# A gated attention and feed-forward kernel: the first batch's load and weight sequence written anew, x of the first batch centred on ScalarE, FP4 values multiplied without their power of two, the last stage in three VectorE passes

## Chip, core and metric

The kernel runs on one NeuronCore of a Trainium2 chip. The time is the device time of one execution in microseconds. The kernel before took 1310.73 us (median of 3 runs, 1310.73 to 1311.33).

## What is computed

x has 16 batches of 512 tokens with 512 features, in float32. The reference, cut:

```python
xn = _layernorm(x)                                   # per token, over 512 features
state, action = xn @ Ws, xn @ Wa                     # rank 64
weights = softmax(causal(state @ action.T / 8))
s = (weights @ xn) @ Wo.T + bo
w_gu, w_down = _dequant_fp4(...), _dequant_fp4(...)  # 4-bit values times a float16 scale per 128 inputs
gate, up = xn @ w_gu.T                               # 2 x 1408 columns
y = (silu(gate) * up) @ w_down.T
y = y / sqrt(mean(y * y) + 1e-6)
out = x + s * silu(y)
```

## The kernel before

The tokens of a batch lie in four tiles of 128 (t, in some places n), the 512 features in four of 128 (k), and the 1408 inner columns in 11 tiles (i, or G = 11 b + i over the batches b). Every float32 operand is split into two float16 parts (hi and lo), so a product is two or three matmuls of 128x128 with 512 columns.

`gate(i, k)` and `up(i, k)` are two matmuls each into one of three PSUM banks (`ring`). The four-bit weights have a scale for each 128 inputs; so between k and k+1 the bank is multiplied by the ratio of two scales, by `gate_scale` (ScalarE) and `up_scale` (ScalarE or VectorE). Then come `gate_tanh` (ScalarE), `gate_product` and `hidden` (VectorE), `hidden_parts` (GpSimd; it makes h_hi and h_lo), and `down(i, k)`, two matmuls into `y`, scaled by `down_scale` between tiles. `aux_half(index, part)` does the attention's products, half a slot at a time, in the bank `aux`; `aux_read` takes them out: slot S or SA is state and action, V the product with Wo, E the scores, G the weighted sum.

Five engines run lists of calls that are written out by hand, one list for the first batch (`is_first`), one for batches 1 to 15, and one for what is left behind the last batch (`not work`). An engine goes through its list in order and waits at a semaphore where an input is missing, so all that stands behind a waiting call waits too. SyncE's list is the queue of nearly all transfers.

Before the first gated product there are these steps. x is loaded tile by tile (L259); VectorE takes the statistics (`bn`, `first_stats`), GpSimd the reciprocal root (`first_rstd`), VectorE normalises (`norm`, L1339) into `xq`, ScalarE writes the hi part (`x_high`, L918), VectorE the lo part (`x_low`), and SyncE turns the tile (`turn_x`, a transposing DMA). The FP4 words are loaded on ScalarE's queue (L908, L910), masked (`keep_words`) and made into float16 patterns by eight VectorE operations for each one or two columns (`chunk_values`). Such a pattern is the value times a power of two; `scale_values` (ScalarE, L925) multiplies it by 16384, and `turn_w(c)` turns column c into `w_all`. Wo, Ws and Wa are brought to a common size by a factor from the sum of their squares: `square_wsa`, `square_wo`, `weight_sums`, `weight_total`, `weight_scale`, then `wsa_parts`, `wo_scale`, `wo_high`, `wo_low`, `turn_wo`, and the constants in `attn_consts`.

Behind the last batch y is turned back by TensorE (`tokens_back`), and for each token tile there are a sum of squares (`square_y`), `rms` on GpSimd, a tanh (`tanh_y`), `half_y`, `gated_y` and the addition of x (`add_y`, on GpSimd for tiles 0 and 1, on VectorE for 2 and 3).

## Time and profile before

| | |
|---|---|
| median of 3 runs | 1310.73 us |
| the profiled execution's own time | 1311.55 us |
| its span, first to last instruction | 1309.7 us |
| TensorE matmuls busy | 1262.4 us, 5969 instructions |
| VectorE, ScalarE, GpSimd busy | 1104.3, 1000.4, 779.5 us |
| mean granted TensorE clock | 0.996 of 2.4 GHz |
| moved by DMA | 102.63 MB, mean 78 GB/s |

The profile is of one execution. Its span begins with the first instruction of the program on the core and leaves out what the device time has around it, 1.85 us here. An idle engine costs something only if what it waits for, or what waits for it, lies on the way to the end.

### The profile page before, as it was taken

Reading aid. Unit: us, or ns where it says so; the run is one execution under the profiler, and the core shown is the slowest. Engines: PE = TensorE matmul, PEld = TensorE weight load, DVE = VectorE, ACT = ScalarE, POOL = GpSimd, SP = SyncE. Lnnn points to the kernel's source line nnn. Section 1 sums busy time; section 2 is a strip of 40 time slices with the busy share of each in tenths; the row PEclk is TensorE's granted clock in tenths of the full one; section 3 lists DMA queues with packets and bytes.
Section 4 is the critical chain, followed back from the end, with each engine's and each line's share of the span. In section 5 each row is a group of like instructions: output and inputs, shape, how many; then the busy total and the mean of one; then the engine's idle time right before and its main releaser. Section 6 shows DMA issues by size and latency. Waiting matters only on the chain. (4 is left out here: it accounts for less than half of the span.)

```text
span 1309.7 us, 19079 instructions
## 1 busy us (share of the span) xinstructions
PE 1262.4 (96%) x5969; PEld 558.6 (43%) x5969; DVE 1104.3 (84%) x1862; ACT 1000.4 (76%) x1766; POOL 779.5 (60%) x1098
## 2 busy tenths in 40 slices
PE   1999999999999999999999999999999999999995
PEld 0344444444444444444444444444444444444442
DVE  6687888979889798888979889897988979888786
ACT  4896777868778687877868777786877868777785
POOL 3342856748476573856748476574847648475563
PEclk9999999999999999999999999999999999999998
DMA  9424142240524314142240434315152341424212
GB/s 208 82 55 101 41 131 48 55 115 19 129 47 95 83 28 129 37 129 48 64 113 19 120 48 110 68 37 128 29 129 47 76 102 27 113 47 104 47 47 81
DMA packets 227858, 102.63 MB, mean 78 GB/s; under 512 B 202015, under 2 KB 202538, under 8 KB 227758
## 3 DMA queue, kind: packets, MB, share of 16 engines
q1 hardware_dynamic: 224158, 100.34, 33.3%
q10 hardware_dynamic: 3600, 1.08, 0.5%
q8 instruction: 48, 0.79, 0.3%
q14 instruction: 52, 0.43, 0.1%
HBM read 36.24 MB, written 16.78 MB: 40 GB/s over the span
## 5 line engine op out<-in xcount | busy, mean ns | idle before, releaser
L466 PE MATMUL ring<-x,w_all 128*128 128x512 f16 x2816 | 736.6, 381 | 11.0 <-DMA x<-x_parts 5.9
L1478 DVE TENSOR_SCALAR ring<-ring,ratio 128x512 f32<-128x512 f32 x516 | 387.4, 754 | 111.0 <-PE ring L466 101.4
L970 ACT ACTIVATE ring<-ring,ratio 128x512 f32<-128x512 f32 x528 | 347.3, 660 | 91.1 <-PE ring L466 84.8
L466 PEld LDWEIGHTS ring<-x,w_all 128*128 128x128 f16 x2816 | 260.4, 98 | 361.5 <-ACT ring L970 48.7
L1001 ACT ACTIVATE y<-y,ratio_d 128x512 f32<-128x512 f32 x480 | 304.2, 662 | 31.9 <-PE y L489 31.1
L1903 POOL CAST h_hi<-h 128x512 f16<-128x512 f32 x175 | 118.6, 678 | 272.0 <-DVE h L1501 272.0
L488 PE MATMUL y<-h_hi,w_all 128*128 128x512 f16 x704 | 266.8, 379 | 0.5 <-DVE h_lo L1611 0.5
L489 PE MATMUL y<-h_lo,w_all 128*128 128x512 f16 x704 | 266.8, 379 | 0.0
L1905 POOL TENSOR_TENSOR h_lo<-h,h_hi 128x512 f16<-128x512 f32 x175 | 225.1, 1286 | 14.0
L553 PE MATMUL aux<-wo,x 128*128 128x512 f16 x768 | 186.2, 379 | 0.0
L1487 DVE SCALAR_TENSOR_TENSOR th<-th,ring 128x512 f32<-128x512 f32 x176 | 119.8, 681 | 37.3 <-ACT th L990 37.3
L1501 DVE SCALAR_TENSOR_TENSOR h<-ring,sc_h,th 128x512 f32<-128x512 f32 x176 | 130.9, 744 | 15.0 <-PE ring L466 10.9
L990 ACT ACTIVATE th<-ring,sc_tanh 128x512 f32<-128x512 f32 x176 | 121.0, 687 | 28.0 <-PE ring L466 26.0
L1512 DVE TENSOR_SCALAR y<-y,ratio_d 128x512 f32<-128x512 f32 x160 | 120.2, 752 | 2.1 <-PE y L489 1.6
L553 PEld LDWEIGHTS aux<-wo,x 128*128 128x128 f16 x768 | 74.6, 98 | 91.2 <-DVE a_lo L1454 4.1
L488 PEld LDWEIGHTS y<-h_hi,w_all 128*128 128x128 f16 x704 | 68.9, 98 | 82.8 <-DVE h_lo L1611 1.0
L489 PEld LDWEIGHTS y<-h_lo,w_all 128*128 128x128 f16 x704 | 68.9, 98 | 80.3
L1963 POOL TENSOR_TENSOR fin<-fin 128x512 f32<-128x512 f32 x60 | 76.0, 1267 | 43.9 <-DVE fin L1576 43.9
L553 PE MATMUL aux<-v_hi,pt 128*128 128x512 f16 x320 | 97.8, 379 | 0.0
L1024 ACT ACTIVATE v_hi<-aux 128x512 f16<-128x512 f32 x64 | 38.3, 598 | 76.1 <-PE aux L553 76.1
L1928 POOL COPY y_planes<-yt 128x512 uint16<-128x512 uint16 x60 | 36.9, 615 | 77.6 <-ACT yt L1005 68.7
L553 PE MATMUL aux<-v_lo,pt 128*128 128x512 f16 x160 | 60.6, 379 | 0.0
(136 smaller groups left out, 1294.8 us busy)
## 6 DMA issues: line engine op xcount, KB each, us to landing
xn<-in_L_attn_x_dram SPq DMA_DIRECT2D x16, 1024.0 KB, 5.9
out_dram<-fin SPq DMA_DIRECT2D x64, 256.0 KB, 2.4
fin<-in_L_attn_x_dram SPq DMA_DIRECT2D x60, 256.0 KB, 3.0
xn<-in_L_attn_x_dram SPq DMA_DIRECT2D x4, 256.0 KB, 3.4
att<-in_L_attn_Wo_dram SPq DMA_DIRECT2D x1, 1024.0 KB, 8.7
x<-x_parts SPq DMA_TRANSPOSE x64, 3.2
pt<-p_parts SPq DMA_TRANSPOSE x64, 2.8
y_turn<-y_planes SPq DMA_TRANSPOSE x60, 3.1
```

What stands on the lines that cost most here:

```text
L466: last = nc.tensor.matmul(bank[:, :], w_all[:, column, k, :], x16[:, parity, part, k % KT, :], start=(k % KT == 0 and part == 0), stop=(pa ...
L488: nc.tensor.matmul(y[k][:, :], w, h_hi[:, hs, :], start=(ii == 0), stop=False, skip_group_check=True)
L489: nc.tensor.matmul(y[k][:, :], w, h_lo[:, hs, :], start=False, stop=True, skip_group_check=True)\
L553: last = nc.tensor.matmul(aux[:, :], lhs, rhs, start=(m == 0), stop=(m == count - 1))
L970: nc.scalar.activation(bank[:, :], bank[:, :], ACT.Copy, scale=ratio[:, G % STEPS, k:k + 1])\
L990: nc.scalar.activation(th[:, G % 2, :], ring_of(2 * G)[:, :], ACT.Tanh, scale=sc_tanh[:, n:n + 1])\
L1001: nc.scalar.activation(y[k][:, :], y[k][:, :], ACT.Copy, scale=ratio_d[:, k, ii:ii + 1])\
L1478: nc.vector.tensor_scalar(bank[:, :], bank[:, :], ratio[:, n, k:k + 1], None, ALU.mult)\
L1487: nc.vector.scalar_tensor_tensor(th[:, G % 2, :], th[:, G % 2, :], 1.0, ring_of(2 * G)[:, :], ALU.add, ALU.mult).then_inc(gated_done, 1)
L1501: nc.vector.scalar_tensor_tensor(h32[:, G % 2, :], ring_of(2 * G + 1)[:, :], sc_h[:, n:n + 1], th[:, G % 2, :], ALU.mult, ALU.mult).then_i ...
L1512: nc.vector.tensor_scalar(y[k][:, :], y[k][:, :], ratio_d[:, k, ii:ii + 1], None, ALU.mult)\
L1905: nc.gpsimd.tensor_tensor(h_lo[:, s, :], h32[:, G % 2, :], h_hi[:, s, :], ALU.subtract).then_inc(hlo_done, 1)
```

## The change

It consists of five parts.

1. The first loads. ScalarE issues only the words of column 0 (gate, up and down); the words of all other columns go to SyncE, right behind x. Ws and Wa are issued by ScalarE behind its work on x (`load_scores`), Wo and the bias by SyncE behind the turns of x and of the first column (`load_wo`). ScalarE loads its table, with a tanh of 128x4, before it needs it.
2. In the first batch ScalarE computes mean - x (`center`) in place of `norm`, and the hi and the lo part multiply it by -1024 rstd, a factor that GpSimd makes in one more step (`minus_rstd`). The other batches stay as they are.
3. `scale_values` is gone. `turn_w` waits for `chunk_values` itself, and 16384 goes into the constants sc_tanh, sc_h and sc_y.
4. In the last stage all tiles go one way: `half_y` is y times attention, `gated_y` as before, `add_y` multiplies by r2s and adds x, all three on VectorE; GpSimd does `rms` for two tiles at a time (`rms_pair`), and has no addition left.
5. All lists are in another order.

```diff
@@ sync
-            for n, w in enumerate((Ws, Wa)):
+            for t in range(2):
                 for q in range(4):
-                    sp.dma_start(wsa32[32 * q:32 * q + 32, :, n * RANK:(n + 1) * RANK],
-                                 w.rearrange("(k w q) r -> q w k r", w=32, q=4)[q]).then_inc(d_wsa, 16)
-            sp.dma_start(att[:, :, :], Wo.rearrange("(t p) h -> p t h", p=P)).then_inc(d_wo, 16)
-            sp.dma_start(bias[:, :], bo.partition_broadcast(P)).then_inc(d_bo, 16)
+                    sp.dma_start(words_at(q, 1, STEPS, t), gu_words[q][:, t * STEPS + 1:(t + 1) * STEPS, :]).then_inc(d_gu, 16)
+            sp.dma_start(raw_words[:, :, 16:DWORDS], d_words[:, :, 16:DWORDS]).then_inc(d_down, 16)
+
+            def load_wo():
+                sp.dma_start(att[:, :, :], Wo.rearrange("(t p) h -> p t h", p=P)).then_inc(d_wo, 16)
+                sp.dma_start(bias[:, :], bo.partition_broadcast(P)).then_inc(d_bo, 16)
...
                 def turn_w(c):
 
                     p = (c + 1) // 2
-                    sp.wait_ge(value_scaled, c + 1)
+                    sp.wait_ge(value_ready, p + 1)
...
@@ scalar
+            def center(t):
+                act.wait_ge(aggr_done, t + 1)
+                nc.scalar.activation(in_lanes(xq[:, t, :]), by_lanes(xn[:, t, :]), ACT.Identity, bias=mv[:, t, 0:1],
+                                     scale=-1.0).then_inc(xn_done, 1)
...
-                nc.scalar.activation(x_parts[:, t, 0, :], xq[:, t, :], ACT.Copy, scale=XSCALE).then_inc(xhi_done, 1)
-
-            def scale_values(c):
-
-                p = (c + 1) // 2
-                act.wait_ge(value_ready, p + 1)
-                own = values[:, p % 2, c - chunks(p)[0], :]
-                nc.scalar.activation(own, own, ACT.Copy, scale=VALUE).then_inc(value_scaled, 1)
+                if is_first(B):
+                    act.wait_ge(rstd_done, t + 1)
+                    factor = minus_rstd[:, t:t + 1]
+                else:
+                    factor = XSCALE
+                nc.scalar.activation(x_parts[:, t, 0, :], xq[:, t, :], ACT.Copy, scale=factor).then_inc(xhi_done, 1)
...
@@ vector, the last stage
                     dve.wait_ge(stored[t], 16 * (b - 1))
-                    if t < 2:
-                        dve.wait_ge(ytanh_done, k + 1)
-                        dve.wait_ge(r2s_done, k + 1)
-                        nc.vector.scalar_tensor_tensor(dst, y[t][:, :], r2s[:, t:t + 1], att[:, t, :], ALU.mult,
-                                                       ALU.mult).then_inc(fa_done, 1)
-                    else:
-                        dve.wait_ge(sq_done, k + 1)
-                        nc.vector.tensor_tensor(dst, y[t][:, :], att[:, t, :], ALU.mult).then_inc(fa_done, 1)
+                    dve.wait_ge(sq_done, k + 1)
+                    nc.vector.tensor_tensor(dst, y[t][:, :], att[:, t, :], ALU.mult).then_inc(fa_done, 1)
...
@@ vector, the list of batches 1 to 15, at its end
                 down_scale(7, 3)
+                gated(3)
+                hidden(9)
                 up_scale(10, 0)
-                hidden(9)
                 up_scale(10, 1)
```

The lists show the moves best as each engine's instructions. SyncE, from the load of x on in the first batch; first before, then after (names are those of the tiles: `fin` holds the FP4 words, `prob` holds Ws and Wa, `att` holds Wo):

```order
L259 DMA xn<-in_L_attn_x_dram 128x512 x4
L262 DMA prob<-in_L_attn_Ws_dram 32x4x64 x4
L262 DMA prob<-in_L_attn_Wa_dram 32x4x64 x4
L264 DMA att<-in_L_attn_Wo_dram 128x4x512
L265 DMA bias<-in_L_attn_bo_dram 128x512
L310 DMA_TRANSPOSE w_all<-values 128x12x128
L297 DMA_TRANSPOSE x<-x_parts 128x8x128
L271 DMA xn<-in_L_attn_x_dram 128x4x512
L297 DMA_TRANSPOSE x<-x_parts 128x8x128 x3
L310 DMA_TRANSPOSE w_all<-values 128x12x128 x2
L303 DMA_TRANSPOSE wo<-yt 128x8x128 x4
```

```order
L266 DMA xn<-in_L_attn_x_dram 128x512 x4
L269 DMA fin<-in_L_ffn_gate_up_packed_dram 32x10x64 x8
L270 DMA fin<-in_L_ffn_down_packed_dram 128x4x160
L306 DMA_TRANSPOSE x<-x_parts 128x8x128 x4
L319 DMA_TRANSPOSE w_all<-values 128x12x128
L273 DMA att<-in_L_attn_Wo_dram 128x4x512
L274 DMA bias<-in_L_attn_bo_dram 128x512
L319 DMA_TRANSPOSE w_all<-values 128x12x128 x4
L280 DMA xn<-in_L_attn_x_dram 128x4x512
L312 DMA_TRANSPOSE wo<-yt 128x8x128 x4
```

The four turns of x now come first, then column 0, then Wo; the next batch's x has moved from between the turns of x to behind column 3.

TensorE at the start, from the first gated product to the first `down` (y<-h_hi), before and after:

```order
L415 MATMUL aux<-w_square,ones 128x2
L466 MATMUL ring<-x,w_all 128x512 x18
L553 MATMUL aux<-x,wsa_hi 128x512 x2
...
L466 MATMUL ring<-x,w_all 128x512 x12
...
L466 MATMUL ring<-x,w_all 128x512 x2
L488 MATMUL y<-h_hi,w_all 128x512
```

```order
L476 MATMUL ring<-x,w_all 128x512 x4
L430 MATMUL aux<-ident,s_max 1x128
L476 MATMUL ring<-x,w_all 128x512 x10
L434 MATMUL aux<-s_top,ones 128x1
L476 MATMUL ring<-x,w_all 128x512 x2
L425 MATMUL aux<-w_square,ones 128x2
L476 MATMUL ring<-x,w_all 128x512 x12
...
L476 MATMUL ring<-x,w_all 128x512 x4
...
L476 MATMUL ring<-x,w_all 128x512 x8
L498 MATMUL y<-h_hi,w_all 128x512
```

Each gap stands for six matmuls of the state and action slot. Before `down` there are now 40 ring matmuls in place of 32, and the sums over the weights (w_square) stand among them, where they stood ahead of them.

VectorE at the end of the last batch, before and after, with the banks' numbers; ring1 is the bank of up(9, .), ring0 that of up(10, .):

```order
L1512 TENSOR_SCALAR y3<-y3,ratio_d 128x512
L1478 TENSOR_SCALAR ring0<-ring0,ratio 128x512
L1501 SCALAR_TENSOR_TENSOR h32<-ring1,sc_h,th 128x512
L1478 TENSOR_SCALAR ring0<-ring0,ratio 128x512
L1512 TENSOR_SCALAR y3<-y3,ratio_d 128x512
```

```order
L1517 TENSOR_SCALAR y3<-y3,ratio_d 128x512
L1581 SCALAR_TENSOR_TENSOR fin<-fin 128x512
L1506 SCALAR_TENSOR_TENSOR h32<-ring1,sc_h,th 128x512
L1483 TENSOR_SCALAR ring0<-ring0,ratio 128x512 x2
L1517 TENSOR_SCALAR y3<-y3,ratio_d 128x512
```

hidden(9) (h32<-ring1) now stands ahead of up_scale(10, 0), and gated(3) (fin<-fin) ahead of both. On TensorE up(9, 3) has moved from ahead of up(10, 0) to behind it.

## Rows read from the trace of the kernel before

**Rows 1.** The page: busy time, share of the span and instructions of each engine.

```profile
PE 1262.4 (96%) x5969; PEld 558.6 (43%) x5969; DVE 1104.3 (84%) x1862; ACT 1000.4 (76%) x1766; POOL 779.5 (60%) x1098
```

**Rows 2.** Stretches: start:end and length in us, busy us (instructions), PEclk, DMA share, GB/s.

```profile
31.00:46.00 15.00, 11.83 (x36) 3.44 (x37) 9.67 (x20) 10.08 (x15) 6.63 (x6) 0.89 0.67 109
46.00:110.00 64.00, 63.35 (x294) 27.56 (x293) 47.60 (x89) 57.80 (x92) 22.11 (x26) 1.00 0.46 90
110.00:1285.00 1175.00, 1174.85 (x5499) 521.44 (x5498) 1010.76 (x1668) 906.38 (x1621) 731.42 (x1018) 1.00 0.32 73
```

**Rows 3.** The same in stretches of 3 us, in the ramp.

```profile
40.00:43.00 3.00, 1.10 (x5) 0.53 (x6) 2.30 (x6) 1.09 (x2) 2.35 (x2) 0.94 0.61 118
43.00:46.00 3.00, 3.00 (x9) 0.59 (x8) 3.00 (x6) 1.32 (x2) 1.77 (x2) 0.50 0.76 144
```

**Rows 4.** TensorE's waits: what it waited for, us in total, times, longest.

```profile
PE ring L466 <- DMA x<-x_parts: 5.9, 1, 5.9
...
PE ring L466 <- DVE th L1487: 2.2, 1, 2.2
```

**Rows 5.** Timeline of the start: start us, duration us, engine, line, instruction.

```profile
4.48 0.45 ACTq L910 DMA_DIRECT2D fin<-n_L_ffn_down_packed_dram  x1
...
5.04 0.23 DVE L1407 TENSOR_SCALAR is_zero<-ring 128x88 f32<-128x88 f16 x1
...
7.34 0.19 DVE L1422 TENSOR_TENSOR ratio_d<-sc_d,is_zero_d 128x40 f32<-128x40 f32 x1
...
10.09 1.28 ACT L918 ACT_TABLE_LOAD   x1 [10.09 <-issue]
...
14.78 0.25 DVE L1364 TENSOR_SCALAR fin<-fin 128x192 int32<-128x192 int32 x1
...
16.16 0.25 DVE L1375 TENSOR_SCALAR values<-fin 128x384 uint16<-128x384 uint16 x1
16.45 1.48 ACT L925 ACTIVATE values<-values 128x1536 f16<-128x1536 f16 x1 [1.70 <-DVE values L1375]
...
17.96 1.53 SPq L310 DMA_TRANSPOSE w_all<-values  x1
...
31.09 1.01 PE L466 MATMUL ring<-x,w_all 128*128 128x512 f16 x2 [5.93 <-DMA x<-x_parts]
```

**Rows 6.** The list of DMA issues: count, median us from issue to landing.

```profile
w_all<-values SPq DMA_TRANSPOSE x11, 3.9
```

**Rows 7.** Two lines of ScalarE: count, ns min/median/max, first and last start.

```profile
L955 ACT ACTIVATE y_planes<-att,w_scale x4: 1187/1190/1202, 27.9 to 35.4; 128x512 f32<-128x512 f32 x4
...
L918 ACT ACTIVATE x_parts<-xq x64: 614/621/654, 12.3 to 1192.4; 128x512 f16<-128x512 f32 x64
```

**Rows 8.** Timeline of the ramp.

```profile
21.87 1.90 ACT L944 ACTIVATE v_hi<-att 128x2048 f16<-128x2048 f32 x1
...
25.44 1.10 POOL L1882 TENSOR_TENSOR w_scale<-w_sum,const 128x2 f32<-128x2 f32 x1 [10.16 <-DVE w_sum L1427]
...
41.90 4.49 PE L466 MATMUL ring<-x,w_all 128*128 128x512 f16 x12 [2.17 <-DVE th L1487]
...
47.96 0.38 PE L488 MATMUL y<-h_hi,w_all 128*128 128x512 f16 x1
```

**Rows 9.** Timeline of GpSimd at the end of batch 7.

```profile
661.91 1.16 POOL L1905 TENSOR_TENSOR h_lo<-h,h_hi 128x512 f16<-128x512 f32 x1
```

**Rows 10.** Timeline of the end.

```profile
1285.05 1.03 PE L466 MATMUL ring<-x,w_all 128*128 128x512 f16 x4
...
1286.36 0.74 DVE L1501 SCALAR_TENSOR_TENSOR h<-ring,sc_h,th 128x512 f32<-128x512 f32 x1
1286.50 0.61 PE L466 MATMUL ring<-x,w_all 128*128 128x512 f16 x2 [0.42 <-DVE ring L1478]
...
1303.39 0.69 ACT L1059 ACTIVATE prob<-y,r 128x512 f32<-128x512 f32 x1 [1.50 <-DVE fin L1591]
...
1305.66 1.40 DVE L1605 SCALAR_TENSOR_TENSOR fin<-fin,r2s,xn 128x512 f32<-128x512 f32 x2
```

More of the change, by code:

```diff
@@ L279, in store @@
                 def store(t):
-                    if not work and t >= 2:
-                        sp.wait_ge(add_last, t - 1)
+                    if not work:
+                        sp.wait_ge(add_last, t + 1)
                     else:
@@ L346, in iteration @@
                     turn_x(0, 3)
+                    turn_w(0)
+                    load_wo()
                     turn_w(1)
                     turn_w(2)
+                    turn_w(4)
+                    turn_w(3)
+                    load_next()
                     turn_wo(0)
@@ L609, in iteration @@
                     aux_half(0, 1)
-                    gate(2, 0)
+                    up(1, 3)
+                    gate(2, 1)
+                    up(2, 0)
+                    gate(3, 0)
                     down(0, 0)
                     down(0, 1)
-                    up(1, 3)
-                    up(2, 0)
                     down(0, 2)
-                    gate(2, 1)
+                    down(0, 3)
                     aux_half(1, 0)
@@ L619, in iteration @@
                     gate(2, 2)
+                    gate(3, 1)
+                    down(1, 0)
                     up(2, 1)
-                    down(0, 3)
                     gate(2, 3)
@@ L658, in iteration @@
+                    aux_half(5, 0)
                     down(2, 3)
                     down(3, 0)
+                    down(3, 1)
+                    gate(4, 3)
+                    gate(5, 1)
+                    up(4, 2)
+                    aux_half(6, 0)
+                    aux_half(6, 1)
+                    up(5, 0)
                     gate(5, 2)
                     up(4, 3)
-                    down(3, 1)
+                    down(3, 2)
                     up(5, 1)
                     gate(5, 3)
+                    gate(6, 0)
@@ L676, in iteration @@
                     down(4, 1)
                     gate(6, 2)
+                    gate(7, 0)
+                    up(6, 2)
                     aux_half(9, 0)
+                    gate(6, 3)
+                    up(6, 3)
                     aux_half(9, 1)
-                    up(6, 1)
-                    gate(6, 3)
-                    gate(7, 0)
+                    down(4, 2)
+                    down(4, 3)
+                    gate(7, 1)
+                    up(7, 0)
                     aux_half(10, 0)
-                    down(4, 2)
@@ L788, in iteration @@
                 aux_half(5, 0)
-                up(2, 3)
+                gate(3, 2)
                 up(3, 1)
                 aux_half(5, 1)
-                gate(3, 2)
+                up(2, 3)
                 down(1, 0)
+                gate(3, 3)
+                up(3, 2)
                 down(1, 1)
-                down(1, 2)
-                up(3, 2)
-                gate(3, 3)
                 gate(4, 0)
@@ L800, in iteration @@
                 aux_half(6, 1)
+                down(1, 2)
                 up(3, 3)
@@ L841, in iteration @@
                 aux_half(10, 0)
-                gate(7, 1)
-                up(7, 0)
                 down(4, 3)
                 down(5, 0)
+                up(7, 0)
                 up(6, 3)
                 gate(7, 2)
+                down(5, 1)
                 up(7, 1)
-                down(5, 1)
                 gate(8, 0)
@@ L1094, in iteration @@
+                    gate_scale(0, 2)
+                    up_scale(0, 1)
                     square_wo()
-                    scale_values(1)
-                    scale_values(2)
-                    wsa_parts()
+                    gate_scale(1, 0)
+                    gate_tanh(0)
+                    up_scale(0, 2)
                     wo_scale(0)
                     wo_scale(1)
+                    wsa_parts()
                     wo_high(0)
-                    gate_scale(0, 0)
+                    wo_high(1)
@@ L1147, in iteration @@
+                    down_scale(1, 2)
+                    gate_scale(4, 0)
+                    aux_read(4)
+                    down_scale(2, 0)
+                    gate_scale(4, 1)
+                    gate_scale(5, 0)
+                    down_scale(2, 1)
+                    gate_scale(4, 2)
+                    down_scale(2, 2)
+                    up_scale(4, 1)
                     aux_read(5)
-                    up_scale(3, 2)
-                    gate_scale(4, 2)
-                    scale_values(7)
@@ L1385, in keep_words @@
                 dve.wait_ge(scale_link, 1)
-                if part == 0:
-                    dve.wait_ge(d_down, 16)
+                dve.wait_ge(d_down0 if part == 0 else d_down, 16)
                 dve.wait_ge(d_gu0 if part == 0 else d_gu, 128)
@@ L1623, in iteration @@
                     half_y(0)
-                    gated_y(0)
                     half_y(1)
                     half_y(2)
+                    gated_y(0)
+                    half_y(3)
+                    add_y(0)
                     gated_y(1)
                     gated_y(2)
-                    half_y(3)
                     gated_y(3)
+                    add_y(1)
                     add_y(2)
```

705 lines of the change are left out of this document (339 added, 366 removed).

## The prediction

> **What bounds the kernel now.** I read the page's busy line first: TensorE is busy 96% of 1309.7 us, the next engine 84% [rows 1]. Then I cut the span into stretches. From 110 to 1285 us TensorE is busy 1174.85 of 1175.00 us, with 5499 instructions, so 0.214 us for each [rows 2]. Nothing that VectorE, ScalarE or GpSimd save there can shorten this part; only a new TensorE wait could lengthen it. That leaves three places: the time before the first product of the gated part, the ramp behind it, and the end. The first product starts at 31.09 [rows 5], and the list of waits puts 5.9 us of that on a transfer of x and a further 2.2 us, later, on the gate's product on VectorE [rows 4]. From 31 to 46 us TensorE starts only 36 matmuls, 7.7 us of work at 0.214 in 15 us; from 46 to 110 us it starts 294, 62.9 us of work in 64 us [rows 2]. At the end TensorE waits for the scalings of the last tile [rows 10], and then VectorE and ScalarE take turns to 1307.06 (1305.66 plus 1.40) [rows 10], 2.6 us before the span ends.
>
> **The start.** Today ScalarE first issues loads and its table load comes only at 10.09; VectorE normalises; the values wait for their power of two on ScalarE (1.48) before SyncE may turn them, and the turn of w leaves at 17.96, ahead of all of x [rows 5]. Three of four tiles of x then stand behind it and behind the load of the next batch, which is why x lands last.
> In the new order ScalarE has only nine load issues ahead of the table; the ninth ends at 4.93 [rows 5]. Table load 1.28 and a very short tanh (0.3, estimated from nothing better than the 0.15 to 0.25 of small VectorE rows) give 6.5. Then four centrings and four high parts. No row shows a centring on ScalarE; the nearest is the scaling of Wo with the same reordering of columns, 1.19, and a high part is 0.62 [rows 7]. I take 1.19 (between 0.62, a plain pass, and that): 4 x 1.19 + 4 x 0.62 = 7.2, so ScalarE ends at 13.7. VectorE does low parts as they come, but has scale_prep between the second and the third: first to last row 5.04 to 7.53, so 2.5 us, from about 10.9 to 13.4. Two low parts at 0.7 and the first masks at 0.5 bring 15.2, chunk_values(0) as today 1.63 (14.78 to 16.41) gives 16.9 [rows 5]. SyncE issues turn_x(3) at 15.3 and is held 1.5 us by it, like the 1.53 of [rows 5], so turn_w(0) leaves at about 17.2, lands 3.9 us later [rows 6], and with 0.2 for the hop and 0.2 for the eight weight loads that now go out meanwhile the first product starts at **21.5**, 9.6 us earlier. Range 20.3 (a centring at 0.9) to 23.5 (each turn half as long again beside other transfers).
>
> **The ramp gives most of it back.** The large Wo load, the sums over the weights and the scaling of Wo were done or begun before 31 us; now they stand behind the first product, on ScalarE between the ring scalings. The chain, with S the first product: each of the first steps is two matmuls at the slow clock (result after 1.01) and a scaling of 0.6 to 0.7, so up_scale(0, 1) ends at S+6.3; the square of Wo 1.90 plus its accumulator read, 0.2 more [rows 8], S+8.4; the two small matmuls and w_sum 0.7, S+9.1; the power on GpSimd 1.10 and hops 0.2 [rows 8], S+10.4 = 31.9. From there ScalarE has four wo_scale (4 x 1.19), four wo_high and two wsa passes (6 x 0.65), three ring scalings (2.0): 10.7 without a wait, and some 0.3 of waits: 42.9. wo_low(3) on GpSimd then costs 1.2 (the same kind of subtraction as [rows 9], 1.16), hidden_parts(0) 0.6 + 1.16: first down matmul at **46.0**. Today it stands at 47.96 [rows 8]. Counting the order of TensorE: 44 matmuls of 512 columns come before it today, 52 in the new order, so 8 x 0.214 = 1.7 us of work more is behind it. Gain at this point 1.96 + 1.7 = **3.7 us** of the 9.6. Bounds: 5.1 us if ScalarE never waits and the copy into parts starts 1.4 us sooner; 0.8 us if the slow clock lasts until then (below).
> The eleven scale_values go: 1.48 each on ScalarE, eight of them behind 46 us. TensorE's shortfall from 46 to 110 us is 64 - 62.9 = 1.1 us [rows 2], which is all that this can return. I take 0.7, range 0 to 1.1. In the first 46 us they are already counted. What their work was hidden under is TensorE; nothing else comes of it.
>
> **The clock.** After 2.17 us without work [rows 8] the granted clock falls: 0.94 in 40 to 43, 0.50 in 43 to 46, that is 1.2 instead of 2.4 GHz, and only 9 matmuls start in those 3 us, where 14 fit at the full clock [rows 3]. The new ramp has TensorE earlier but with more holes (between S+8 and S+12 there is one ring step). If it stays at 1.2 GHz, the 28 matmuls left at S+15.4 = 36.9 take 0.43 each, 12.0 us, and the first down comes at 48.9: -0.9 + 1.7 = 0.8 us of gain. I take one stretch at the full clock, one fall at the hole, and the full clock again once gate(1, 2) and the first half of S run closely.
> The Trainium skill (TensorE: Matmul & The Clock Gate, HAM oscillation) says that idle gaps between bursts put the clock back to half and that the cost is paid again at every burst; it speaks against an earlier start with holes. By it the gain at the first down would be the lower bound, 0.8 us; by the row, where the clock came back within the next 3 us of close work, 3.7.
>
> **The body.** No operation is added or removed in batches 1 to 15, only moved. I looked for the closest wait, at a batch's end. With T the start of up(10, 0): today hidden(9) follows up_scale(10, 0); now it comes first, and its input up(9, 3) is 0.43 behind T. So hidden(9) runs T+1.06 to 1.80 (0.74 [rows 10]), up_scale(10, 0) to T+2.5, h_lo at T+3.7 (0.6 and 1.16 [rows 9] behind it). TensorE wants up(10, 1) at T+2.6 and down(9, 0) at T+3.9, as six matmuls of the aux slot lie between. Margins 0.1 and 0.15: no stall, price 0. Bounds 0 and +3.
>
> **The end.** In the last batch those six matmuls are missing. up(10, 1) started 1.45 behind T (1286.50 against 1285.05) [rows 10]; now it has to wait for up_scale(10, 0) at T+2.5. The chain of scalings, product, hidden parts behind it is unchanged: **+1.1 us**, or +1.0 as down(-1, 2) finds its scaling sooner. Then the last stage: today ScalarE's last tanh starts at 1303.39 because it waits for VectorE, and three pairs alternate [rows 10]. Now all four squares come first (one each 0.77, to 1298.7 on today's times), the power for two tiles at once costs 0.55 to 1.10 [rows 8], the tanh run from 1298.9. VectorE has three half_y before it and from 1299.6 nine passes more at about 0.65, the last ending at 1305.4: **-1.6 us** against 1307.06. Three stores now leave 0.7 us apart; I add nothing for it (bound +0.5).
>
> **Sum.** -3.7 - 0.7 + 0 + 1.0 - 1.6 = **-5.0 us**. The profiled execution took 1311.55 us with a span of 1309.7; by the sum 1306.6 and 1304.7. It is 0.8 above the median of 1310.73, so the median becomes **1305.7**.
>
> **Rivals.** (a) The early start carries through: the ramp keeps 8 of the 9.6 us, since TensorE's 52 matmuls are ready and ScalarE's waits of today at the ramp disappear. Against it: the Wo chain is ScalarE's own work, 10.7 us in any order. 1310.7 - 8 - 0.7 - 0.6 = 1301.4. Chance 0.13.
> (b) The start is given back: first down at 48.9, by a clock that stays low, or by w(1) landing 3 us later than it is wanted (its masks wait for the large word loads). For it: 9 matmuls in 3 us at the low clock [rows 3]. Against it: TensorE would then be busy, and a busy TensorE got its clock back. 1310.7 - 0.8 - 0.3 - 0.6 = 1309.0. Chance 0.17.
> (c) Slower: the margin at the batch end is too small. Place: up(10, 1) and down(9, 0), 14 boundaries. If hidden(9) is 0.7 us later than worked out (or a subtraction of GpSimd's, 1.16 [rows 9], such as add_x(3), stands in the way of h_lo), each boundary loses 0.55, +7.7 us: 1313.4. It turns to "same" from 0.2 us each and to slower from 0.55. For it: margins of 0.1. Against: gated(3), which releases add_x(3), ends before T. Chance 0.08.
> The forecast has 0.62.
> A measurement of this kernel tells about 0.2% (2.6 us) from nothing. Faster than 1308.1: forecast 0.62, (a) 0.13, a little of (b): 0.78. Within 0.2%: 0.14. Slower: 0.08. The range reaches from (a) to past (b): 1301.5 to 1309.5.
>
> **What would show it.** First ring matmul at 20.3 to 23.5; ScalarE's centrings at 1.1 to 1.2 each; the first down matmul at 44.6 to 48; a granted clock of 0.50 somewhere between 30 and 42; TensorE busy all but 0.5 us from 110 to 1280; up(10, 1) of the last batch 2.5 behind up(10, 0); 5.8 us from the first gated_y to the end of the last VectorE pass. A wait of TensorE that comes back in every batch would make the prediction wrong, as would a first down matmul past 48.

## The result, and the profile after

The changed kernel takes 1316.42 us (median of 6 runs, 1314.95 to 1318.46), the kernel before beside it 1310.73 (1308.93 to 1311.74). The ratio is 1.0047, with a 95% interval of 1.0036 to 1.0058: slower by 0.5%, where the forecast was 1305.7 and the range ended at 1309.5. The profiled execution took 1315.5 us with a span of 1313.4.

Of the page the busy line; TensorE's instructions are as many as in [rows 1]:

```profile
PE 1269.2 (97%) x5969; PEld 561.1 (43%) x5969; DVE 1105.9 (84%) x1860; ACT 999.3 (76%) x1760; POOL 763.0 (58%) x1093
```

The stretches of the changed kernel: start:end and length, busy us (instructions) of TensorE, weight loads, VectorE, ScalarE, GpSimd, granted clock, DMA share, GB/s.

```profile
31.00:34.00 3.00, 1.94 (x4) 0.26 (x4) 1.27 (x5) 2.47 (x4) 0.65 (x1) 0.50 1.08 180
...
40.00:43.00 3.00, 3.00 (x8) 1.06 (x7) 0.38 (x1) 1.77 (x5) 2.34 (x3) 0.50 0.62 121
43.00:46.00 3.00, 3.00 (x14) 1.23 (x12) 1.56 (x6) 2.87 (x5) 1.68 (x2) 0.93 0.75 141
46.00:110.00 64.00, 64.00 (x303) 28.81 (x302) 51.18 (x96) 48.15 (x86) 22.79 (x28) 1.00 0.45 81
110.00:1285.00 1175.00, 1170.13 (x5454) 518.53 (x5453) 1009.10 (x1656) 907.72 (x1609) 716.72 (x1014) 1.00 0.31 73
```

The last two rows answer to [rows 2]. From 46 to 110 us TensorE starts 303 matmuls in place of 294. From 110 to 1285 us it starts 5454 in place of 5499, at the same granted clock: 45 fewer, 9.7 us of work at 0.2155 us each. Idle time went from 0.2 to 4.9 us, which is half of that (a short wait lies within the modelled end of the matmul before, so "busy" hides the rest). The start won and the body lost.

The start and the first down product in the timeline of the changed kernel (start, duration, engine, line, instruction), against [rows 5] and [rows 8]:

```profile
4.97 1.28 ACT L915 ACT_TABLE_LOAD   x1 [4.97 <-issue]
...
6.38 1.18 ACT L925 ACTIVATE xq<-xn,mv 128x512 f32<-128x512 f32 x1
7.59 0.72 ACT L939 ACTIVATE x_parts<-xq,minus_rstd 128x512 f16<-128x512 f32 x1
...
21.02 1.01 PE L476 MATMUL ring<-x,w_all 128*128 128x512 f16 x2 [16.41 <-DMA w_all<-values]
...
28.29 1.04 PE L476 MATMUL ring<-x,w_all 128*128 128x512 f16 x4 [1.67 <-DMA w_all<-values]
...
46.67 0.38 PE L498 MATMUL y<-h_hi,w_all 128*128 128x512 f16 x1
```

The first ring matmul comes at 21.02 (forecast 21.5), the first down product at 46.67 (forecast 46.0). At 110 us TensorE has done 5.0 us more work than before (with each matmul counted as 0.2155 us for 512 columns, 35.4 of the 110 us are not covered, against 40.4 before); the forecast was 3.7 + 0.7 = 4.4.

The loss shows between the same call of two batches. The first product of V in batch 5 and in batch 6 (the first batch is 0), changed kernel:

```profile
428.77 0.39 PE L563 MATMUL aux<-wo,x 128*128 128x512 f16 x1
...
507.55 0.39 PE L563 MATMUL aux<-wo,x 128*128 128x512 f16 x1
```

That is 78.78 us; before it was 78.19. Over the 14 distances from batch 1 to batch 15 the changed kernel takes 1104.6 us and the kernel before 1094.8: 9.8 us. I laid the starts of the matmuls beside TensorE's list of calls and took off 0.2155 us for each. What is left over at the same call in each of batches 2 to 14 is a recurring wait: before, 0.13 us at up(1, 1), 0.09 at gate(2, 3), and 0.06 or less at four more calls, 0.40 in all. After, 0.30 at V's first half (`aux_half(0, 0)`), 0.29 at up(8, 2), 0.16 at up(1, 3), 0.15 at up(9, 0), 0.09 at V's third half (`aux_half(3, 0)`, where the product for the third token tile begins) and 0.03 at up(1, 1), 1.02 in all. There is none at up(10, 1) or down(9, 0), where the prediction had looked. Batches 9, 10 and 11 lose 0.58, 0.19 and 0.74 us more at up(3, 2). So of the 9.8 us some 8.4 recur in every batch, and 1.5 come from these three.

The wait at up(8, 2), with VectorE first, then GpSimd, then TensorE:

```profile
408.37 0.74 DVE L1506 SCALAR_TENSOR_TENSOR h<-ring,sc_h,th 128x512 f32<-128x512 f32 x1
409.03 0.68 DVE L1581 SCALAR_TENSOR_TENSOR fin<-fin 128x512 f32<-128x512 f32 x1
409.63 1.10 DVE L1352 SCALAR_TENSOR_TENSOR x_parts<-xq,x_parts 128x512 f16<-128x512 f32 x1
410.65 0.75 DVE L1483 TENSOR_SCALAR ring<-ring,ratio 128x512 f32<-128x512 f32 x1
...
409.18 1.00 POOL L1903 CAST h_hi<-h 128x512 f16<-128x512 f32 x1 [3.84 <-DVE h L1506]
410.26 1.48 POOL L1905 TENSOR_TENSOR h_lo<-h,h_hi 128x512 f16<-128x512 f32 x1
...
410.95 0.38 PE L499 MATMUL y<-h_lo,w_all 128*128 128x512 f16 x1
411.45 1.47 PE L476 MATMUL ring<-x,w_all 128*128 128x512 f16 x6
```

up_scale(8, 1) is the pass at 410.65; it ends at 411.40, and up(8, 2) starts at 411.45, where TensorE was ready at 411.17. The pass stands behind gated(2) and x_low(b + 1, 2), which nobody wants yet, and the second of them takes 1.10 instead of 0.68 us. In the same time GpSimd's cast takes 1.00 where it takes 0.61 alone, and its subtraction 1.48 instead of 1.15. By these times either would be enough for the wait: without the 0.42 us of the slow pass, or with one of the two passes behind it, up_scale(8, 1) ends before TensorE is ready.

The wait at the head of a batch: VectorE, then TensorE.

```profile
426.51 0.76 DVE L1483 TENSOR_SCALAR ring<-ring,ratio 128x512 f32<-128x512 f32 x1 [0.74 <-PE ring L476]
427.30 0.68 DVE L1457 SCALAR_TENSOR_TENSOR state<-aux,state 64x512 f16<-64x512 f32 x1
428.02 0.69 DVE L1459 SCALAR_TENSOR_TENSOR a_lo<-aux,action 64x512 f16<-64x512 f32 x1
...
428.25 0.38 PE L499 MATMUL y<-h_lo,w_all 128*128 128x512 f16 x1
```

TensorE could start V at 428.47 (0.22 behind its last matmul). The low part of action ends at 428.71, and V starts at 428.77.

The end, timeline of the changed kernel, against [rows 10]:

```profile
1292.29 1.04 PE L476 MATMUL ring<-x,w_all 128*128 128x512 f16 x4 [1.08 <-DVE ring L1483]
...
1305.07 0.69 DVE L1597 SCALAR_TENSOR_TENSOR fin<-th,fin 128x512 f32<-128x512 f32 x1 [0.66 <-ACT th L1072]
...
1308.74 2.07 DVE L1604 SCALAR_TENSOR_TENSOR fin<-fin,r2s,xn 128x512 f32<-128x512 f32 x3
```

up(10, 1) of the last batch waits for up_scale(10, 0), 2.5 us behind up(10, 0) as forecast, and from the first gated_y to the end of the last pass it is 5.74 us (forecast 5.8).

### The profile page after: what moved, and what is told of

It is laid out like the page before. It is cut to its first block and busy times, and to the rows that moved or that the text cites. A ratio compares the mean times of both kernels' runs of the same rounds, so it can differ in the third digit from the quotient of the medians.

```text
span 1313.4 us, 19077 instructions
## 1 busy us (share of the span) xinstructions
PE 1269.2 (97%) x5969; PEld 561.1 (43%) x5969; DVE 1105.9 (84%) x1860; ACT 999.3 (76%) x1760; POOL 763.0 (58%) x1093
## 5 line engine op out<-in xcount | busy, mean ns | idle before, releaser
L476 PE MATMUL ring<-x,w_all 128*128 128x512 f16 x2816 | 722.8, 382 | 26.3 <-DMA w_all<-values 18.1
L476 PEld LDWEIGHTS ring<-x,w_all 128*128 128x128 f16 x2816 | 264.3, 98 | 373.7 <-DVE ring L1483 54.8
L1015 ACT ACTIVATE y<-y,ratio_d 128x512 f32<-128x512 f32 x480 | 307.6, 661 | 20.1 <-PE y L499 17.5
L1903 POOL CAST h_hi<-h 128x512 f16<-128x512 f32 x175 | 112.5, 643 | 249.9 <-DVE h L1506 249.9
L1905 POOL TENSOR_TENSOR h_lo<-h,h_hi 128x512 f16<-128x512 f32 x175 | 233.8, 1336 | 14.1
L1551 DVE SCALAR_TENSOR_TENSOR att<-aux,rinv,bias 128x512 f32<-128x512 f32 x64 | 48.0, 751 | 23.6 <-issue 21.7
```

What stands on the lines that cost most here:

```text
L476: last = nc.tensor.matmul(bank[:, :], w_all[:, column, k, :], x16[:, parity, part, k % KT, :], start=(k % KT == 0 and part == 0), stop=(pa ...
L1015: nc.scalar.activation(y[k][:, :], y[k][:, :], ACT.Copy, scale=ratio_d[:, k, ii:ii + 1])\
L1905: nc.gpsimd.tensor_tensor(h_lo[:, s, :], h32[:, G % 2, :], h_hi[:, s, :], ALU.subtract).then_inc(hlo_done, 1)
```

## The experiments

"The batch" is the distance from a batch's first gated product to the next one's, worked out from the trace. Before is 1310.49 us in the first four, 1310.92 in e5 to e8, 1310.49 in e9 and e10.

| kernel | median us | ratio to before (95%) | the batch, us |
|---|---|---|---|
| the change | 1316.42 | 1.0047 (1.0036 to 1.0058) | 78.79 |
| e1 | 1306.55 | 0.9963 (0.9953 to 0.9973) | 78.19 |
| e2 | 1323.14 | 1.0097 (1.0083 to 1.0110) | 78.76 to 80.15 |
| e3 | 1319.62 | 1.0071 (1.0058 to 1.0085) | 79.22 |
| e4 | 1317.57 | 1.0057 (1.0044 to 1.0070) | 79.04 |
| e5 | 1313.59 | 1.0021 (1.0010 to 1.0031) | 78.33 or 78.84 in most |
| e6 | 1313.12 | 1.0022 (1.0013 to 1.0031) | 78.31 or 78.82 in most |
| e7 | 1315.19 | 1.0038 (1.0026 to 1.0050) | 78.31 or 78.82 in most |
| e8 | 1308.77 | 0.9985 (0.9976 to 0.9993) | 78.19 |
| e9 | 1309.19 | 0.9989 (0.9980 to 0.9997) | 78.35 |
| e10 | 1306.43 | 0.9968 (0.9958 to 0.9979) | 78.22 |

**e1: all of the change, but the old order in batches 1 to 15.**

```diff
@@ all five engines, lists of batches 1 to 15; the end of VectorE's as an example
-                gated(3)
-                hidden(9)
                 up_scale(10, 0)
+                hidden(9)
                 up_scale(10, 1)
```

> The changed kernel, with the call lists of batches 1 to 15 taken back to those of the kernel before, on all five engines; start, values and last stage stay new. Theory 1 (the new order of the batches 1 to 15 costs 0.60 us in each, 78.79 against 78.19 between the first gates of two batches): the period is back at 78.19 and the time falls by 14 x 0.6 and a little, 8.5 to 9.5 us below the changed kernel, 1307 to 1308, so 3 us faster than the kernel before. Rival (the longer period comes with the state in which the new start leaves the engines, or from the missing scale_values, and the lists have no part): the period stays near 78.8 and the time near 1316.

It took 1306.55 us, 9.9 less than the change and 0.4% less than before; this is the fastest I have, with e10. The stretch that lost 45 matmuls has 38 of them back:

```profile
110.00:1285.00 1175.00, 1173.72 (x5492) 520.52 (x5491) 1010.36 (x1667) 904.53 (x1620) 730.25 (x1019) 1.00 0.32 74
```

The pass x_low, by its groups (count, busy us, mean ns), in the changed kernel and in e1, each in its own fence:

```profile
L1352 DVE SCALAR_TENSOR_TENSOR x_parts<-xq,x_parts 128x512 f16<-128x512 f32 x60 | 47.0, 784 | 0.0
```

```profile
L1352 DVE SCALAR_TENSOR_TENSOR x_parts<-xq,x_parts 128x512 f16<-128x512 f32 x60 | 40.9, 682 | 0.0
```

60 passes with 6.1 us more busy time: 0.42 us in one pass of four. So the slow pass belongs to the order and not to the operation.

**e2: the kernel before with the new order in batches 1 to 15 alone.** The same edit the other way round.

```diff
@@ all five engines, lists of batches 1 to 15, on the kernel before; the end of VectorE's
+                gated(3)
+                hidden(9)
                 up_scale(10, 0)
-                hidden(9)
                 up_scale(10, 1)
```

> The kernel before, with the call lists of batches 1 to 15 of the changed kernel alone. Theory 1: period 78.79, time 1310.7 + 9 = 1319 to 1320. Rival: period 78.19 and no difference.

1323.14 us: the order alone costs 12.7 us. With e1 that settles which part makes the kernel slower. It is 3 us more than expected, and the trace has them at two places: 12.2 us over the 14 distances, as five batches in place of three wait at up(3, 2), up to 1.20 us, and 1.0 us behind the first gated product of the last batch (0.86 us for that product's earlier place in the order taken off), as the prediction's +1.0 had it for the end.

**e3: hidden(9) and up(9, 3) back to their old places.**

```diff
@@ tensor, batches 1 to 15
+                up(9, 3)
                 gate(10, 2)
                 aux_half(12, 0)
                 up(10, 0)
-                up(9, 3)
@@ vector, batches 1 to 15
-                hidden(9)
                 up_scale(10, 0)
+                hidden(9)
                 up_scale(10, 1)
```

> The changed kernel, in batches 1 to 15 with up(9, 3) ahead of gate(10, 2) and up(10, 0) on TensorE, and up_scale(10, 0) ahead of hidden(9) on VectorE, as the kernel before has them relative to each other. Theory (the 0.30 us stall before the first matmul of slot V0 is the late low half of state and action, which stands behind hidden(9) and two up_scale): that stall goes in all 15 batches, -4.5 us, and in the last batch up(10, 1) comes 1.1 us sooner: 1316.4 - 5.5 = 1311. Rival (a stall that is taken away comes back at the next wait, since the same VectorE work is still due before up(1, 3)): the 0.16 us stall before up(1, 3) grows and the period falls by less than 0.1: 1315.

The wait at V's first half is gone. Two new ones came, 0.17 us at up(9, 3) and 0.55 at down(-2, 0), and the kernel takes 3.2 us more than the change. My theory fell. The rival had it that the wait moves, and it does; but it had named up(1, 3), which kept its 0.16 us, and 1315 us in place of 1319.62.

**e4: one pass later.**

```diff
@@ vector, batches 1 to 15
-                x_low(b + 1, 2)
                 up_scale(8, 1)
+                x_low(b + 1, 2)
```

> The changed kernel, in batches 1 to 15 with x_low(2) of the next batch behind up_scale(8, 1) on VectorE instead of ahead of it. Theory (the 0.29 us stall before up(8, 2) is up_scale(8, 1), late behind an x_low that takes 1.10 us there): the stall goes, -0.29 x 15 = -4.3 us, 1312. Rival (the work only moves: the next waits, up(9, 0) with 0.15 us, grow by as much): less than 1 us.

1317.57 us, 1.2 more than the change, where the theory had 4.3 less. up(8, 2) no longer waits, but down(6, 3) does, 0.32 us, and up(9, 0) waits 0.37 instead of 0.15. The passes show why (VectorE, then GpSimd):

```profile
409.05 0.69 DVE L1352 SCALAR_TENSOR_TENSOR x_parts<-xq,x_parts 128x512 f16<-128x512 f32 x1
409.65 1.60 DVE L1344 TENSOR_SCALAR xq<-xn,mv,rstd 128x512 f32<-128x512 f32 x1
411.18 0.74 DVE L1517 TENSOR_SCALAR y<-y,ratio_d 128x512 f32<-128x512 f32 x1
...
409.03 1.73 POOL L1905 TENSOR_TENSOR h_lo<-h,h_hi 128x512 f16<-128x512 f32 x1
```

x_low is at its 0.69 us, but now next_norm(3) meets GpSimd's subtraction and takes 1.60 us. The collision had moved to the next pass.

**e5: take three passes out of the crowded stretch.**

```diff
@@ vector, batches 1 to 15
-                gated(2)
                 x_low(b + 1, 2)
                 up_scale(8, 1)
-                next_norm(3)
+                gated(2)
                 down_scale(5, 3)
                 up_scale(8, 2)
                 gate_product(8)
-                gated_half(3)
+                next_norm(3)
...
                 up_scale(9, 1)
+                gated_half(3)
@@ scalar, batches 1 to 15: silu_tanh(3) one call later, behind gate_scale(9, 0)
```

> The changed kernel with four calls of batches 1 to 15 put elsewhere, all of them around the stretch in which VectorE is busy without a hole (407.7 to 418.1 us in the profiled execution): on VectorE gated(2) behind up_scale(8, 1), next_norm(3) behind gate_product(8), gated_half(3) behind up_scale(9, 1); on ScalarE silu_tanh(3) behind gate_scale(9, 0), since it waits for gated(2). Theory (TensorE waits at up(8, 2) 0.29 us and at up(9, 0) 0.15 us in each batch because work of VectorE that nobody waits for stands ahead of the scaling and the product): both waits go, the batch takes 78.35 instead of 78.79 us, 15 x 0.44 = 6.6 us, 1309.8. Rival (VectorE's queue is full there and a wait only changes its place, as in the two trials of a single move): the batch stays within 0.1 us of 78.79 and the time at 1315 to 1318.

1313.59 us, 2.8 less than the change, where 6.6 had been expected: neither theory nor rival. No batch waits at up(8, 2). Of batches 2 to 14 five have no wait at up(9, 0) either, and eight wait 0.50 us there. One of each kind; batch 4, which waits (VectorE, then GpSimd):

```profile
410.88 0.75 DVE L1483 TENSOR_SCALAR ring<-ring,ratio 128x512 f32<-128x512 f32 x1
411.54 1.67 DVE L1581 SCALAR_TENSOR_TENSOR fin<-fin 128x512 f32<-128x512 f32 x1
413.13 0.75 DVE L1517 TENSOR_SCALAR y<-y,ratio_d 128x512 f32<-128x512 f32 x1
...
411.51 1.15 POOL L1905 TENSOR_TENSOR h_lo<-h,h_hi 128x512 f16<-128x512 f32 x1
```

and batch 5, which doesn't:

```profile
490.38 0.68 DVE L1581 SCALAR_TENSOR_TENSOR fin<-fin 128x512 f32<-128x512 f32 x1
490.97 0.76 DVE L1517 TENSOR_SCALAR y<-y,ratio_d 128x512 f32<-128x512 f32 x1
...
490.35 1.72 POOL L1905 TENSOR_TENSOR h_lo<-h,h_hi 128x512 f16<-128x512 f32 x1
```

The two passes start 0.03 us apart in both. In one batch GpSimd's takes its usual 1.15 us and VectorE's takes 1.67, ending 0.55 us behind GpSimd's. In the other VectorE's takes its usual 0.68 and GpSimd's 1.72, ending 1.01 us behind. The two don't share; one passes and the other stands. The Trainium skill (SBUF — State Buffer, section Who interferes with whom) has it that the port pair that VectorE and GpSimd share is an exclusive lock, and that a VectorE instruction with two SBUF inputs contends with a GpSimd instruction that reads SBUF. The trace agrees for gated(2) and x_low, which read two SBUF tiles: 0.68 alone, 1.67 and 1.10 beside GpSimd. The order of calls is the same in all these batches, so the 0.50 us are the price of the collision alone: the batches from 2 on that have neither this wait nor one at up(3, 2) take 78.33 us, those with this wait alone 78.84.

**e6: besides, V's first half one call later.**

```diff
@@ tensor, batches 1 to 15, on the kernel of e5
-                aux_half(0, 0)
                 gate(0, 1)
+                aux_half(0, 0)
```

> The kernel of the trial before, and on TensorE gate(0, 1) one call ahead of aux_half(0, 0), so that the products with the state's low part start 0.43 us later. Theory (the 0.30 us at the head of each batch are the state's low part, which VectorE ends 0.30 us after TensorE is ready for it, and gate(0, 1) has its scaling by then): that wait goes too, the batch takes 78.05 us, 15 x 0.30 = 4.5 us less than without it: 1305.3. Rival (the wait is passed on to gate(0, 1), whose scaling on ScalarE ends 0.2 us before it is wanted, or to the scaling behind it): 0.1 us of it at most is saved in each batch, 1308.5 or more.

V's first half doesn't wait now, but up(0, 0), a few calls on, waits 0.28 us: it needs the product of the step before, whose tanh stands on ScalarE behind two scalings of y. The kernel takes 1313.12 us, no less than e5 that could be told. The wait was passed on, as the rival said, though to another call than it had named.

**e7: the first list, column 1 ahead of Wo.**

```diff
@@ sync, first batch, on the kernel of e6
                 turn_w(0)
-                load_wo()
                 turn_w(1)
+                load_wo()
                 turn_w(2)
```

> The kernel of the trial before, and in the first list of SyncE the load of Wo and of the bias one call later, behind turn_w(1). Theory (the chain over Wo sets the first down matmul, about 46 us; the 1.67 us that gate(1, 0) waits for w(1) at 28.3 us lie in front of that chain's own wait and are made up for): TensorE does not wait at gate(1, 0), yet at 46 us no more than 0.5 us are left of it, and if Wo lands later for it the chain loses as much: the time stays within 0.5 us of the trial before. Rival (every wait of TensorE in the ramp is lost for good): 1.2 to 1.7 us less than the trial before.

gate(1, 0) waits 0.53 instead of 1.67 us. Wo lands later for it, and TensorE then waits 1.67 us for its square:

```profile
26.97 1.89 PE L476 MATMUL ring<-x,w_all 128*128 128x512 f16 x4 [0.53 <-DMA w_all<-values]
...
32.00 0.56 PE L425 MATMUL aux<-w_square,ones 128*128 128x2 f32 x2 [1.67 <-ACT v_hi L958]
```

1315.19 us against 1313.12 for e6: no gain. The rival is out: the wait that went was not 1.2 to 1.7 us of time. That it would cost 2 us more was expected by neither. Wo's later landing is one part, by the wait for its square. Another may be the level at which TensorE ran (below), since these four matmuls take 0.47 us each; how large each part is, this trace does not tell.

**e8: without scale_values, on the kernel before.**

```diff
@@ sync, on the kernel before
-                    sp.wait_ge(value_scaled, c + 1)
+                    sp.wait_ge(value_ready, p + 1)
@@ scalar: the eleven scale_values(c) left out
@@ vector
-                ... 0.5 / XSCALE ...    1.0 / XSCALE ...    H_BOUND
+                ... 0.5 * VALUE / XSCALE ...    VALUE / XSCALE ...    H_BOUND * VALUE
```

> The kernel before with one part of the change alone: the eleven scale_values are gone, turn_w waits for the values themselves, and the power of two is in the three scale factors. Theory (the prediction's sums: turn_w(0) leaves 1.5 us sooner and all turns of x stand behind it on SyncE, so the first ring matmul comes 1.5 us sooner, at 29.6; of the rest of ScalarE's time, 1.48 us each, only 0.7 us comes back before 110 us): 1310.7 - 2.2 = 1308.5. Rival (the first ring matmul is set by x alone, and the ramp by the chain over Wo, on which only three of the scale_values stand): between 1310.0 and 1310.7, the same within what can be measured.

1308.77 us, where the theory said 1308.5, but not on its way. The first ring matmul stays where it was, since it waits for x; the gain comes behind it:

```profile
31.22 1.01 PE L465 MATMUL ring<-x,w_all 128*128 128x512 f16 x2 [5.42 <-DMA x<-x_parts]
...
41.14 2.07 PE L465 MATMUL ring<-x,w_all 128*128 128x512 f16 x8 [0.60 <-DVE th L1468]
...
46.13 0.38 PE L487 MATMUL y<-h_hi,w_all 128*128 128x512 f16 x1
```

The wait of 2.17 us at 41.90 [rows 8] is 0.60, the granted clock stays at 1.00, and the first down product comes 1.8 us earlier. Not all of that need be the eleven passes. The kernel of e2 has the same first batch as the kernel before, with `scale_values`; in its profile this wait is 0.8 us, the clock stays at 1.00 too, and the first down product comes at 47.00, against 47.96 before and 46.13 here. So 0.9 us in front of that product are left beside e2, and 1.8 beside before. Behind it, up to the first gated product of batch 1, e8 gains 0.5 us on both. The median says 2.2 us in all. The number was right and the step wrong.

**e9: gated(2) and next_norm(3) out of GpSimd's way, and the tanh forward.**

```diff
@@ vector, batches 1 to 15, on the changed kernel
-                gated(2)
                 x_low(b + 1, 2)
                 up_scale(8, 1)
-                next_norm(3)
                 down_scale(5, 3)
                 up_scale(8, 2)
                 gate_product(8)
-                gated_half(3)
+                gated(2)
+                next_norm(3)
...
                 up_scale(9, 1)
+                gated_half(3)
@@ tensor: gate(0, 1) ahead of aux_half(0, 0), as in e6
@@ scalar: silu_tanh(3) behind gate_scale(9, 1), gate_tanh(-1) behind gate_scale(0, 0)
```

> The changed kernel with calls of batches 1 to 15 placed so that no pass of VectorE over two SBUF tiles begins beside one of GpSimd: on VectorE gated(2) and next_norm(3) behind gate_product(8), gated_half(3) behind up_scale(9, 1); on ScalarE silu_tanh(3) behind gate_scale(9, 1), gate_tanh(-1) right behind gate_scale(0, 0); on TensorE gate(0, 1) ahead of aux_half(0, 0). Theory (in the trial e5 the wait of 0.50 us at up(9, 0), present in 8 of 13 batches, is the pass gated(2), which took 1.67 instead of 0.68 us when GpSimd's h_lo had begun 0.03 us before it; in e6 the wait of 0.28 us at up(0, 0) is the tanh of the step, on ScalarE behind two scalings of y that nobody wants yet): gated(2) takes 0.69 us in every batch, the waits at up(8, 2), up(9, 0), V's first half and up(0, 0) are gone, what is left is 0.16 at up(1, 3) and 0.09 at V's third half; the batch takes 78.05 to 78.2 us in all, 1305 to 1307. Rival (an order that is this full passes each wait on): the batch takes 78.5 us or more, 1311 or more.

1309.19 us, 7.2 less than the change with the order of the body still almost wholly the new one, and 0.1% less than the kernel before. The pass gated(2) is short in every batch; the group of gated, in e5 and then here:

```profile
L1581 DVE SCALAR_TENSOR_TENSOR fin<-fin 128x512 f32<-128x512 f32 x60 | 49.0, 816 | 0.0
```

```profile
L1581 DVE SCALAR_TENSOR_TENSOR fin<-fin 128x512 f32<-128x512 f32 x60 | 41.1, 685 | 0.0
```

up(8, 2), up(9, 0) and V's first half don't wait. What stays is 0.18 us at up(0, 0), where e6 had 0.28 (the tanh that now stands ahead of the scalings was a part of it), 0.16 at up(1, 3), 0.14 at up(9, 1) and 0.09 at V's third half. The batch is 78.35 us, 0.15 to 0.3 above the theory and 0.15 below the rival's 78.5: neither. The expectation's "no pass of VectorE over two SBUF tiles begins beside one of GpSimd" was not reached either. gated_half, another such pass, takes some 0.98 us in place of 0.74 in two of its four passes in a batch, beside h_hi or h_lo:

```profile
L1573 DVE SCALAR_TENSOR_TENSOR fin<-fin,r2s,att 128x512 f32<-128x512 f32 x60 | 53.7, 896 | 2.4 <-ACT fin L1058 2.4
```

In the changed kernel it is 49.4 us for the 60, in e1 47.2.

**e10: the old order, with two calls moved.**

```diff
@@ vector, batches 1 to 15, on the kernel of e1
-                aux_read(2)
                 up_scale(1, 0)
+                aux_read(2)
@@ scalar, batches 1 to 15
-                down_scale(0, 1)
                 gate_scale(2, 2)
+                down_scale(0, 1)
```

> The kernel of e1 (all of the change, with the order of the kernel before in batches 1 to 15), and in these batches up_scale(1, 0) ahead of aux_read(2) on VectorE and gate_scale(2, 2) ahead of down_scale(0, 1) on ScalarE. Theory (the two waits that the order of before has in every batch, 0.13 us at up(1, 1) and 0.09 us at gate(2, 3), are scalings behind work that is wanted later): both go, the batch takes 77.97 to 78.0 instead of 78.19 us, 15 x 0.2 = 3 us less than e1: 1303.5. Rival (the maximum of the scores comes 0.7 us later, and with it the exponential stands in front of ScalarE's next scaling, so that TensorE waits there): 78.2 us or more, 1306.5 or more.

Both old waits are gone, and V's third half waits 0.26 us in their place: 78.22 us, 1306.43. The same as e1, as the rival said, though it had looked for the new wait at a scaling.

## Why the prediction was wrong

**The start** came out: 21.02 for 21.5, with centrings of 1.18 (estimated 1.19) and high parts of 0.72 (0.62 taken).

**The ramp** came out in its number, 5.0 us for 4.4, and that is partly luck. The prediction had the last link of the chain over Wo, the low part of h on GpSimd, set the first down product, at 46.0, with one fall of the clock at a hole. In the changed kernel that pass ends at 44.76, 1.9 us before the product:

```profile
43.60 1.16 POOL L1905 TENSOR_TENSOR h_lo<-h,h_hi 128x512 f16<-128x512 f32 x1
```

So the chain was put 1.2 us too long, and what held the product until 46.67 were TensorE's own matmuls in front of it, at the lower level of the clock. Eight of the profiled kernels have the same calls up to there. They agree within 0.3 us up to gate(1, 0), at 28.05 to 28.32, and then part. In e4, e3 and e10 the granted clock is near 0.50 in one stretch of 3 us and back behind it, and the first down product comes at 43.90, 43.99 and 44.05. In e6 and in the change it is 0.50 to 43, and the product comes at 46.41 and 46.67. In e1, e9 and e5 it comes at 47.74, 48.06 and 48.13. In e3 the low part of h ends at 43.89, and TensorE comes to the product at 43.99 without a wait: both 2 us earlier than forecast and ahead of the bound of 44.6. Of e1 and e10:

```profile
31.00:46.00 15.00, 12.01 (x33) 4.05 (x32) 6.67 (x20) 12.14 (x17) 8.11 (x8) 1.00 0.69 161
```

```profile
31.00:46.00 15.00, 11.90 (x46) 3.86 (x46) 9.05 (x21) 14.37 (x22) 9.56 (x12) 0.89 0.76 170
```

In e1 TensorE starts 33 matmuls in the 15 us and in e10 46, though the column has 1.00 for e1 and 0.89 for e10 (see the last section). In the changed kernel the granted clock is 0.50 from 31 to 43 us, that is 1.2 GHz, longer than the one stretch of 3 us in [rows 3] on which the forecast went. The Trainium skill (TensorE: Matmul & The Clock Gate, HAM oscillation) says that holes between bursts put the clock back to half and that this is paid at each burst. The trace agrees that the clock stands at half where holes recur, in four 3 us stretches in a row; e3, e4 and e10, with the same list, lost it for one stretch only. A start that differs by up to 4.2 us between executions would also account for e1's runs lying between 1303.5 and 1307.35; there is one trace of each kernel to say it by, and why an execution takes one course or another stays open.

**scale_values** alone were worth 2.2 us in e8. The term of 0.7 us stood for what lies behind the first down product, and e8 shows 0.5 there; the rest came in front of it, where the prediction counted it within the chain.

**The body is the step that failed: "no stall, price 0".** It cost 9.8 us. The prediction took one place among the 154 calls of a batch, the batch's end, worked it out to margins of 0.1 us, and let it stand for the rest; at that place it was right, there is no wait at up(10, 1) or down(9, 0). The waits were where it hadn't looked: the low parts of state and action, on the same VectorE that hidden(9) had made later (e3: with hidden(9) back, that wait is gone); and a stretch from 407.7 to 418.1 us in which VectorE has no hole left, so that a pass 0.42 us longer ends in TensorE's wait. Its bounds of 0 to +3 had no row behind them that the new order could be measured by, and its rival (c) had the mechanism (a margin too small, paid in each batch) at the wrong place and 7.7 us for it, with a chance of 0.08. e1 and e2 put the loss on the order beyond doubt. Of the 0.60 us in a batch e9 gets back 0.44: 0.30 in the crowded stretch, where 0.44 at up(8, 2) and up(9, 0) became 0.14 at up(9, 1), and 0.12 at the head of the batch, where 0.30 became 0.18. In the crowded stretch there are two causes, passes ahead of a scaling that nobody wants yet and their meeting with GpSimd. How the 0.30 divides between the two in the changed kernel I can't say: in e9 both were changed, and in e4, where only one pass moved, a collision of the next pass came in its place. That a collision alone can cost TensorE 0.50 us is shown by e5. The waits at up(1, 3), 0.16, and at V's third half, 0.09, were not tried.

**The last stage** came out, and the term of +1.0 for the last batch in part. From a batch's first gated product to the end of the span e1 has 96.38 us, the kernel before 97.93: 1.55 us, forecast 1.6. The wait at up(10, 1) is there, 1.25 us between the starts and 0.59 in e1 and before. That is 0.7 more and not 1.1, as 0.43 us of its later start is down(8, 3), which now stands ahead of it. The changed kernel has 97.71; its first gated product stands 0.86 us earlier in the order, and 0.47 us remain as the loss beside e1, where +1.0 had been taken. With the old last stage, e2 beside before, the same difference is 1.0.

**In sum**: start and ramp -5.0, body +9.8, end -1.1 (97.71 against 97.93 plus 0.86): +3.7 us, which is the distance of the two spans, 1309.7 and 1313.4. The medians are 5.7 apart: the -5.0 is that of one execution, and by the eight traces above it would be up to 2.8 us more or 1.5 us less in another.

**Open.** Batches 9, 10 and 11 lose up to 0.74 us at up(3, 2), 1.5 us of the 9.8. In batch 9 up_scale(3, 1) stands behind gated_half(0), which waits for a tanh, which waits for GpSimd's root; the last turn of y had landed 0.7 us later in the batch than in batch 8, and GpSimd had waited for it. Why these transfers vary was not tried. It happens in the old order too, less often: in batch 13 of the kernel before (0.10 us), of e8 (0.62) and of e10 (0.53).

## What to carry to other kernels

When a change reorders a loop that runs 15 times, check every call on which the bounding engine waits, not the one that looks closest: 0.6 us in a batch of 78, with three batches that lose more, came to twice the whole gain of the start. Where a helper engine is busy without a hole, order its queue by when its results are wanted, and put the passes that nobody waits for into its idle spots. Test the loop's order apart from everything else (e1), since a good start and a bad loop look like one middling change. Don't read a gain of 1 or 2 us at the start off one trace of each kernel: the same list of calls spread over 4.2 us here.

## What the hardware showed

- gated(2), a VectorE pass that reads two SBUF tiles, and h_lo, a GpSimd pass that reads SBUF, don't run side by side: 0.68 and 1.15 us alone; started within 0.03 us of each other, one keeps its time and the other takes 1.67 (VectorE) or 1.72 (GpSimd). Which of them it is changes from batch to batch of one execution, so a wait of 0.50 us at up(9, 0) came in eight batches of thirteen.
- next_norm, VectorE with one SBUF tile in float32 and two factors of one column, took 1.60 us beside h_lo in e4 and 0.74 in e5, so it is held as well.
- The first batch's list of calls ran the same in eight executions up to 28 us and reached its first down product between 43.90 and 48.13.
- A matmul spacing says more of the clock than the column: in e1 the column has 1.00 from 28 to 31 us, and four matmuls take 1.89 us there, where the changed kernel's take 1.04 (its row from 31 to 46 above also has 1.00, with only 33 matmuls started):

```profile
28.32 1.89 PE L476 MATMUL ring<-x,w_all 128*128 128x512 f16 x4 [1.75 <-DMA w_all<-values]
```
